# A 32-tile transformer kernel: another candidate list, four score banks, weigh turned round, and a start in an order of its own

## The chip, the cores and the metric

The kernel runs on one core of a Trainium2 chip. The time is device microseconds of one execution. Five engines take part, each with its own list of instructions: PE (matrix products and transposes), DVE and POOL (elementwise work on 128 partitions), ACT (activations and copies) and SP, which here issues all DMAs.

## The reference

For 32 tiles of 128 rows and 128 columns, with a context of the same shape, four stages follow each other, each added to its input:

```python
x = x + L0_xattn(layernorm(x), ctx)   # A: 16 heads of 8, rope, softmax over 128 keys
x = x + L0_ffn(layernorm(x))          # B: product-key experts
x = x + L1_xattn(layernorm(x), ctx)   # C: 16 heads, keys taken with strides 1, 2, 4, 8
x = x + L1_ffn(layernorm(x), rhs)     # D: int8-quantised 128x128 product
```

B has 8 heads. For each row and head there are two sets of 32 similarities. The reference takes the 16 best of each set, adds all pairs of them, and keeps the 16 best sums; these choose 16 of 1024 experts (pairs of keys), and `relu` of the sum weighs `gelu(x_norm . down[e])` ahead of `up[e]`:

```python
s1, i1 = top_k(sim[0], 16); s2, i2 = top_k(sim[1], 16)
all_scores = (s1[..., :, None] + s2[..., None, :]).reshape(B, T, 8, 256)
final_scores, pk = top_k(all_scores, 16)
```

D divides each row by its largest absolute value over 127, rounds, multiplies with the rounded right side, and scales back by both.

## The kernel before

Each engine has one instruction list, written as a loop over steps, `for s in range(STEPS): at(s - k, piece)`. A step works on several tiles at once: stage A on tile s-1, the front of B on s-2, the rest of B on s-3, C on s-4, D on s-5 and s-6. Nothing but this list orders an engine, and engines meet at semaphores `S[...]`, which count tiles or heads. PSUM has eight banks (M0, M1, B0, PT, SC of two, H of two); `freed(...)` waits for the last reader of a bank, named at each use.

Stage A. `stats_a`, `mean_a`, `var_a` (DVE) give mean and variance; POOL raises the variance to -0.5 (`roots_ab`, one row for B of tile t and A of tile t+1); `shift_a` (DVE) and `normalise_a` (ACT) follow. PE transposes and projects, `rotate_a` (DVE, tile name `a_rope`) and `rotated_a` (POOL, `a_qkt`) apply rope. `scores` (line 343) makes 16 heads' scores in two pairs of matmuls into the two banks SC; the second pair waits for the exps of the first. `largest` (DVE) takes row maxima, `exps` (ACT) the exponentials, `weights` (PE) turns them, `take_weights` (ACT) copies, and `weigh` (367) multiplies 128x128 weights with 9 columns of values (8 and a one, for the row's sum). `sums_a` (`a_rec`), `heads_a` (`a_o`) and `output_a` lead to `add_x1` (953, writes x1).

Stage B, on DVE unless said: `top_first` takes the 8 largest of each of the 16 sets of 32 by MAX8, `top_rest` (985) replaces them by a low number, `top_second` (991) takes the next 8. POOL's `candidates` (807) adds 50 pairs, all that can be among the 16 best sums. `pairs_first`, `pairs_rest`, `pairs_second` (997 to 1014) find the 16th largest of these, `threshold` keeps it. POOL's `pair_sums(t, h)` (797) adds all 32x32 pairs of one head, 1024 columns, into one of four slots `b_sum`; `expert_weights(t, h)` (1020) on DVE keeps those above the threshold, `b_w`, eight a step. PE turns and adds them over heads in H (`experts`), `weighted` multiplies with gelu, `feed_forward` and `add_x2` close the stage.

C has the same shape as A, with `strided_rows_c` (ACT) copying the context at three strides for `values_c` (441). `root_c` is a POOL row of its own. D: `shift_d`, `normalise_d` (ACT), `amax_d`, `scale_d`, `inverse_d`, `scaled_d`, `rounded_d` (tile `d_yc`), the bf16 product, `scaled_back_d` (`d_d`), and POOL's `result`, which adds x3.

The setup (weights turned by PE and copied by DVE in eight rounds `turn`/`turned`, `key_weights`, the int8 right side) stands inside step s == 1. SP loads x four tiles deep (`load_x`, 245); the second x goes out after all weights.

Of the kernel before, what the change touches and what calls it, by code (L numbers as in the profile page):

```python
# [6 lines left out]
BF16 = mybir.dt.bfloat16  # L7
# [20 lines left out]
PAIRS = [(0, 1, 16), (1, 1, 8), (2, 1, 5), (3, 1, 4), (4, 1, 3), (5, 3, 2), (8, 8, 1)]  # L28
NCAND = sum(a * b for _, a, b in PAIRS)
# [34 lines left out]
def build(nc, x, ctxt, wq0, wk0, wv0, wo0, norm_w, subq, keys, down, up,  # L64
# [7 lines left out]

    def sofar(t):

        return min(max(t + 1, 0), TILES)

    def freed(eng, *users):

        for signal, per, nth, t in users:
            if 0 <= t < TILES:  # L80
                eng.wait_ge(S[signal], per * t + nth)
                return

    with ExitStack() as stack:
# [1165 lines left out]
```

## Time and profile before

| | us |
|---|---|
| median of 3 runs | 1051.83 |
| lowest and highest | 1051.1, 1057.05 |
| the profiled execution | 1051.88 |
| its span | 1050.1 |
| busy in the span: PE, DVE, POOL, ACT | 963.7, 946.0, 779.8, 714.1 |

The profile is one execution's record, instruction by instruction. A row gives the start, the duration, the line and the operation with the names of its tiles (`out<-in`) and its count; what stands in square brackets is idle time of that engine ahead of the row and what ended it. Busy time counts overlaps once. The granted clock is 1.00 for 2.4 GHz and 0.50 for 1.2.

### The profile page before, as it was taken

Reading aid. Unit: us, or ns where it says so; the run is one execution under the profiler, and the core shown is the slowest. Engines: PE = TensorE matmul, PEld = TensorE weight load, DVE = VectorE, ACT = ScalarE, POOL = GpSimd, SP = SyncE. Lnnn points to the kernel's source line nnn. Section 1 sums busy time; section 2 is a strip of 40 time slices with the busy share of each in tenths; the row PEclk is TensorE's granted clock in tenths of the full one; section 3 lists DMA queues with packets and bytes.
Section 4 is the critical chain, followed back from the end, with each engine's and each line's share of the span. In section 5 each row is a group of like instructions: output and inputs, shape, how many; then the busy total and the mean of one; then the engine's idle time right before and its main releaser. Section 6 shows DMA issues by size and latency. Waiting matters only on the chain.

```text
span 1050.1 us, 24568 instructions
## 1 busy us (share of the span) xinstructions
PE 963.7 (92%) x7049; PEld 797.8 (76%) x7049; DVE 946.0 (90%) x4669; ACT 714.1 (68%) x2306; POOL 779.8 (74%) x655
## 2 busy tenths in 40 slices
PE   5778999999999999999999999999999999999884
PEld 3756778787887787878877878788778787887673
DVE  3259999999999999999999999999999999999983
ACT  2246777777778777777777777777867777778543
POOL 0047777888888878888878888888878888878841
PEclk9559999999999999999999999999999999999995
DMA  5000000000000000000000000000000000000000
GB/s 145 1 6 6 7 7 7 9 6 4 10 9 9 10 8 10 9 2 9 9 9 9 9 9 9 3 9 9 10 8 9 10 8 3 8 2 4 4 3 10
DMA packets 20405, 11.21 MB, mean 11 GB/s; under 512 B 3889, under 2 KB 20017, under 8 KB 20145
## 3 DMA queue, kind: packets, MB, share of 16 engines
q1 hardware_dynamic: 20272, 9.65, 3.3%
q8 instruction: 58, 0.95, 0.4%
q14 instruction: 75, 0.61, 0.2%
HBM read 7.54 MB, written 2.10 MB: 9 GB/s over the span
## 4 chain that ended last, share of the span: by engine, by line
DVE 42%; PE 32%; issue 12%; POOL 8%; ACT 5%; SPq 1%; DMA 1%; DVEq 0%; POOLq 0%; ACTq 0%
DVE b_w L1029 12%; PE PT L374 8%; DVE b_rest L988 7%; PE M L422 5%; DVE b_top L982 5%; DVE b_top L994 4%; POOL ab_r L778 4%; PE M L364 4%; PE SC L350 4%; PE H L412 3%; DVE a_nmax L936 3%; ACT a_p L614 3%; POOL b_sum L801 2%; DVE c_nmax L1067 2%; PE B L364 2%
## 5 line engine op out<-in xcount | busy, mean ns | idle before, releaser
L801 POOL TENSOR_TENSOR b_sum<-b_sim 128x1024 f32<-128x1024 f32 x256 | 483.7, 1910 | 51.5 <-DVE b_w L1029 51.5
L1029 DVE SCALAR_TENSOR_TENSOR b_w<-b_sum,b_thr 128x1024 f32<-128x1024 f32 x256 | 336.6, 1318 | 5.1 <-PE H L412 2.0
L412 PE MATMUL H<-const,b_w 128*128 128x128 f32 x2048 | 282.3, 277 | 3.4 <-DVE b_w L1029 3.0
L412 PEld LDWEIGHTS H<-const,b_w 128*128 128x128 f32 x2048 | 240.5, 146 | 5.0 <-DVE b_w L1029 3.6
L614 ACT ACTIVATE a_p<-SC,a_nmax 128x128 f32<-128x128 f32 x512 | 143.1, 385 | 39.9 <-DVE a_nmax L936 39.7
L374 PEld LDWEIGHTS PT<-a_v,a_pt 128*128 128x128 f32 x1024 | 130.9, 200 | 3.5 <-DVE rhs_row L907 1.0
L374 PE MATMUL PT<-a_v,a_pt 128*128 128x9 f32 x1024 | 132.0, 256 | 0.6 <-DVE rhs_row L907 0.6
L778 POOL TENSOR_TENSOR ab_r<-ab_var,neghalf 128x2 f32<-128x2 f32 (+1 forms) x33 | 53.1, 1609 | 104.2 <-DVE ab_var L970 97.2
L824 POOL TENSOR_TENSOR b_cand<-b_top 128x64 f32<-128x64 f32 (+5 forms) x224 | 120.0, 569 | 3.7 <-DVE b_top L994 3.7
L698 ACT ACTIVATE c_p<-SC,c_nmax 128x128 f32<-128x128 f32 (+3 forms) x512 | 111.3, 360 | 1.9 <-DVE c_nmax L1067 1.9
L576 ACT ACTIVATE a_pt<-M 128x512 f32<-128x512 f32 x96 | 57.9, 603 | 54.2 <-PE M L364 54.2
L936 DVE TENSOR_REDUCE a_nmax<-SC 128x4 f32<-128x512 f32 x128 | 84.5, 681 | 4.9 <-PE SC L350 4.9
L350 PE MATMUL SC<-a_kbd,a_qkt 32*128 32x512 f32 x256 | 74.1, 656 | 15.6 <-ACT a_p L614 12.2
L582 ACT ACT_TABLE_LOAD x64 | 82.1, 1283 | 1.1
L988 DVE MATCH_REPLACE8 b_rest<-b_top,b_sim 128x32 f32<-128x32 f32 x512 | 82.9, 181 | 0.0
L788 POOL TENSOR_TENSOR d_r<-d_r,neghalf 128x1 f32<-128x1 f32 x32 | 42.8, 1337 | 50.6 <-DVE d_r L1099 50.6
L403 PE MATMUL H<-b_xst,down_t 128*128 128x128 f32 x512 | 72.1, 285 | 0.0
L364 PEld LDWEIGHTS M<-const,a_p 128*128 128x128 f32 x384 | 44.7, 151 | 34.1 <-issue 24.3
L422 PE MATMUL M<-up_sb,b_cg 128*128 128x128 f32 x512 | 65.3, 281 | 3.1 <-DVE b_cg L1036 3.1
L364 PE MATMUL M<-const,a_p 128*128 128x128 f32 x384 | 64.5, 292 | 3.9 <-ACT a_p L614 3.9
L576 ACT ACTIVATE a_ot<-PT 128x128 f32<-128x128 f32 x32 | 8.9, 277 | 86.9 <-PE PT L381 86.9
L403 PEld LDWEIGHTS H<-b_xst,down_t 128*128 128x128 f32 x512 | 64.5, 198 | 0.0
(161 smaller groups left out, 1978.1 us busy)
## 6 DMA issues: line engine op xcount, KB each, us to landing
a_x<-in_x_dram SPq DMA_DIRECT2D x32, 64.0 KB, 2.0
out_dram<-d_out SPq DMA_DIRECT2D x32, 64.0 KB, 1.8
a_ctx<-in_ctx_dram SPq DMA_DIRECT2D x64, 8.0 KB, 1.7
a_ctx<-in_ctx_dram SPq DMA_DIRECT2D x32, 32.0 KB, 2.0
raw<-in_L_ffn_wq_dram SPq DMA_DIRECT2D x1, 1024.0 KB, 5.3
a_ctx<-in_ctx_dram SPq DMA_DIRECT2D x32, 16.0 KB, 1.8
raw<-n_L_ffn_expert_down_dram SPq DMA_DIRECT2D x1, 512.0 KB, 6.7
up_sb<-in_L_ffn_expert_up_dram SPq DMA_DIRECT2D x1, 512.0 KB, 5.7
```

The costliest lines, as they stand in the source:

```text
L350: pe.matmul(SC[:, (g % 2) * 512:(g % 2) * 512 + 512], a_qkt[32 * g:32 * g + 32, t % 2, 0:P], a_kbd[32 * g:32 * g + 32, t % 2, :, :], start ...
L364: last = pe.transpose(weights_a_at[g][:, j * P:(j + 1) * P], a_p[:, g, j * P:(j + 1) * P], ident)
L374: last = pe.matmul(heads_a_at[:, h * VW:(h + 1) * VW], a_pt[:, g, j * P:(j + 1) * P], a_v[:, t % 2, h, :], start=True, stop=True)
L403: last = pe.matmul(H[:, c * P:(c + 1) * P], down_t[:, c, :], b_xst[:, t % 2, :], start=True, stop=True)
L412: last = pe.matmul(H[:, c * P:(c + 1) * P], b_w[:, h % NW, c * P:(c + 1) * P], ident, start=(h == 0 and c % 4 == 0), stop=(h == EH - 1), i ...
L422: last = pe.matmul(ffn_at, b_cg[:, t % 2, c * P:(c + 1) * P], up_sb[:, c, :], start=(c == 0), stop=(c == EC - 1))
L614: last = act.activation(a_p[:, g, j * P:(j + 1) * P], SC[:, sc:sc + P], ACT.Exp, bias=a_nmax[:, t % 2, h:h + 1])
L801: pool.tensor_tensor(b_sum[:, h % NS, :].rearrange("p (i j) -> p i j", j=NKEY), b_sim[:, t % 2, 2 * h, :].unsqueeze(2).to_broadcast([P, NK ...
L824: last = pool.tensor_tensor(to, one, two, ALU.add)
L936: dve.tensor_reduce(a_nmax[:, t % 2, GROUP * g:GROUP * (g + 1)], SC[:, (g % 2) * 512:(g % 2) * 512 + 512].rearrange("p (h k) -> p h k", k= ...
L988: last = dve.match_replace(b_rest[:, i, :], b_top[:, i, 0:8], b_sim[:, t % 2, i, :], LOW)
L1029: dve.scalar_tensor_tensor(b_w[:, h % NW, :], b_sum[:, h % NS, :], b_thr[:, t % 2, h:h + 1], b_sum[:, h % NS, :], ALU.is_ge, ALU.mult).the ...
```

## The change

- The candidate list. `top_second` goes, and `top_rest` works on one of the two sets of a head. POOL's candidates become 94 for each head: all 32 of the first set with the best of the second, the best of the first with all that remain of the second, and three blocks of pairs; five adds for seven. `pairs_first`, `pairs_rest` and `pairs_second` run over 94 in place of 50.
- Pair sums. POOL makes seven of a tile's eight; head 5's is made by DVE in its place in `b_w` (`pair_sums_here`).
- Scores. All four matmuls are issued together into SC0, SC1, PT and M1, with no wait for exps. The PSUM banks are shared out anew.
- `weigh` is turned: the values (32 columns, zero beyond the ninth) are the weights, the exponentials move; a head's result lies on 32 partitions. `take_heads_a` (ACT, 128x512) copies, `heads_back_a` (PE, four transposes) turns back.
- Roots. One POOL row of three columns for A, B and C, `roots`, in place of two rows; `abc_var` and `abc_r` hold them.
- C's values by four matmuls with strided weights; `strided_rows_c` goes.
- D. DVE subtracts the mean (`centred_d`), ACT scales and rounds (`scaled_d`), `bounded_d` clips; the right side carries its scale in fp32, and one DVE row reads the product, scales and adds x3 (`result`); POOL's row goes.
- Order. Steps 0 to 4 and the setup are written out, one call after another, on PE, ACT, POOL and DVE; loops begin at s = 5 and end two steps later than before, since later stages lag by one or two steps more. In the written part `freed` takes its wait from `by`.

```diff
-PAIRS = [(0, 1, 16), (1, 1, 8), (2, 1, 5), (3, 1, 4), (4, 1, 3), (5, 3, 2), (8, 8, 1)]
-NCAND = sum(a * b for _, a, b in PAIRS)
+BLOCKS = [(0, 2, 7), (2, 2, 4), (4, 4, 2)]
+NCAND = 2 * NKEY + sum(a * b for _, a, b in BLOCKS)
...
+HERE = (5,)
+THERE = tuple(h for h in range(EH) if h not in HERE)
...
+        scores_a_at = (SC[:, 0:512], SC[:, 512:1024], PT[:, :], M1[:, :])
...
-                if pair == 0:
-                    pe.wait_ge(S["a_kbd_ready"], t + 1)
-                    freed(pe, ("c_exp", 2, 2, t - 3), ("a_exp", GROUPS, 4, t - 1))
-                else:
-                    pe.wait_ge(S["a_exp"], GROUPS * t + 2)
-                for g in (2 * pair, 2 * pair + 1):
-                    pe.matmul(SC[:, (g % 2) * 512:(g % 2) * 512 + 512], a_qkt[32 * g:32 * g + 32, t % 2, 0:P],
...
+                for g in range(GROUPS):
+                    pe.matmul(scores_a_at[g], a_qkt[32 * g:32 * g + 32, t % 2, 0:P],
                               a_kbd[32 * g:32 * g + 32, t % 2, :, :], start=True, stop=True).then_inc(S["a_score"], 1)
...
-                    last = pe.matmul(heads_a_at[:, h * VW:(h + 1) * VW], a_pt[:, g, j * P:(j + 1) * P], a_v[:, t % 2, h, :],
-                                     start=True, stop=True)
+                    last = pe.matmul(heads_a_at[32 * j:32 * j + 32, g * P:(g + 1) * P], a_v[:, t % 2, h, :],
+                                     a_pt[:, g, j * P:(j + 1) * P], start=True, stop=True)
...
-            def root_c(t):
-                pool.wait_ge(S["c_var"], t + 1)
-                pool.tensor_tensor(c_r[:, t % 2, 1:2], c_r[:, t % 2, 0:1], neghalf[:, 0:1], ALU.pow)\
-                    .then_inc(S["c_rstd"], 1)
+                if t + 1 < TILES:
+                    pool.wait_ge(S["a_var"], t + 2)
+                if 0 <= t < TILES:
+                    pool.wait_ge(S["b_var"], t + 1)
+                if t >= 2:
+                    pool.wait_ge(S["c_var"], t - 1)
+                lo, hi = of[0], of[-1] + 1
+                pool.tensor_tensor(abc_r[:, t % 2, lo:hi], abc_var[:, t % 2, lo:hi], neghalf[:, lo:hi], ALU.pow)\
+                    .then_inc(S["abc_rstd"], 1)
...
-                wait(pool, S["b_w_ready"], EH * t + h + 1 - NS)
+                q = k - NS if k >= NS else k - NS + len(THERE)
+                wait(pool, S["b_w_ready"], EH * (t if k >= NS else t - 1) + THERE[q] + 1)
...
+                pool.tensor_tensor(b_cand[:, :, 0:NKEY], sim[:, :, 0, :], top[:, :, 1, 0:1].to_broadcast([P, EH, NKEY]),
+                                   ALU.add)
...
+                pool.wait_ge(S["b_t2"], t + 1)
+                pool.tensor_tensor(b_cand[:, :, NKEY:2 * NKEY], b_rest[:, :, :],
+                                   top[:, :, 0, 0:1].to_broadcast([P, EH, NKEY]), ALU.add).then_inc(S["b_cand_ready"], 1)
...
-                for i in range(2 * EH):
-                    last = dve.match_replace(b_rest[:, i, :], b_top[:, i, 0:8], b_sim[:, t % 2, i, :], LOW)
+                for h in range(EH):
+                    last = dve.match_replace(b_rest[:, h, :], b_top[:, 2 * h + 1, 0:8], b_sim[:, t % 2, 2 * h + 1, :], LOW)
...
+            def pair_sums_here(t, h):
+                dve.wait_ge(S["b_sim_ready"], t + 1)
+                place_of_weights(t, h)
+                dve.tensor_tensor(
+                    b_w[:, h % NW, :].rearrange("p (i j) -> p i j", j=NKEY),
...
+                    ALU.add).then_inc(S["b_here_ready"], 1)
...
+            stats_a(0)
+            stats_a(1)
+            mean_a(0)
+            stats_a(2)
+            var_a(0)
+            shift_a(0)
+            turned(0)
...
```

The order of four places follows, a row being a line, an operation, its tiles and its size. First DVE in a steady step, from the second `expert_weights` on: `ab_var` (before) and `abc_var` (after) are the variances, `a_sh`, `b_sh`, `c_sh` the shifts that need POOL's roots. Before:

```order
L1029 SCALAR_TENSOR_TENSOR b_w<-b_sum,b_thr 128x1024
L1129 TENSOR_SCALAR d_yc<-d_yr 128x128
L970 TENSOR_SCALAR ab_var<-b_mv 128x1
L1029 SCALAR_TENSOR_TENSOR b_w<-b_sum,b_thr 128x1024
L1087 TENSOR_TENSOR x<-M,x 128x128
L1091 BN_STATS d_st<-x 128x6
L925 TENSOR_SCALAR a_sh<-a_mv,ab_r 128x1
L1095 BN_AGGR d_mv<-d_st 128x2
L975 TENSOR_SCALAR b_sh<-b_mv,ab_r 128x1
```

After:

```order
L1157 TENSOR_SCALAR abc_var<-a_mv 128x1
L1303 TENSOR_SCALAR abc_var<-c_mv 128x1
L1207 TENSOR_SCALAR abc_var<-b_mv 128x1
L1371 RECIPROCAL d_s<-d_s 128x1
L1375 TENSOR_SCALAR d_s<-d_s,d_r 128x1
L1307 TENSOR_SCALAR c_sh<-c_mv,abc_r 128x1
L1162 TENSOR_SCALAR a_sh<-a_mv,abc_r 128x1
L1212 TENSOR_SCALAR b_sh<-b_mv,abc_r 128x1
L1278 SCALAR_TENSOR_TENSOR b_w<-b_sum,b_thr 128x1024
L1353 TENSOR_SCALAR d_y<-x,d_mv 128x128
L1278 SCALAR_TENSOR_TENSOR b_w<-b_sum,b_thr 128x1024
L1261 TENSOR_TENSOR b_w<-b_sim 128x1024
```

The three variances stand right ahead of the three shifts now, with two small rows of D between; before, STTs (SCALAR_TENSOR_TENSOR, `expert_weights`) and x3 stood between.

Next POOL in a steady step, from the end of the candidates on; `b_sum` is a pair sum, `c_r`, `ab_r`, `abc_r` and `d_r` are roots. Before:

```order
L801 TENSOR_TENSOR b_sum<-b_sim 128x1024 x4
L783 TENSOR_TENSOR c_r<-c_r,neghalf 128x1
L831 TENSOR_TENSOR d_out<-d_d,x 128x128
L778 TENSOR_TENSOR ab_r<-ab_var,neghalf 128x2
L801 TENSOR_TENSOR b_sum<-b_sim 128x1024
L788 TENSOR_TENSOR d_r<-d_r,neghalf 128x1
L794 TENSOR_TENSOR a_qkt<-a_rope 128x256
L801 TENSOR_TENSOR b_sum<-b_sim 128x1024 x3
L824 TENSOR_TENSOR b_cand<-b_top 128x8x16
```

After:

```order
L1019 TENSOR_TENSOR b_sum<-b_sim 128x1024 x4
L998 TENSOR_TENSOR abc_r<-abc_var,neghalf 128x3
L1009 TENSOR_TENSOR a_qkt<-a_rope 128x256
L1019 TENSOR_TENSOR b_sum<-b_sim 128x1024 x2
L1003 TENSOR_TENSOR d_r<-d_r,neghalf 128x1
L1019 TENSOR_TENSOR b_sum<-b_sim 128x1024
L1030 TENSOR_TENSOR b_cand<-b_sim,b_top 128x8x32
L1037 TENSOR_TENSOR b_cand<-b_top 128x8x14
L1037 TENSOR_TENSOR b_cand<-b_top 128x8x8 x2
L1040 TENSOR_TENSOR b_cand<-b_rest,b_top 128x8x32
```

The sum ahead of the roots is the fourth after the candidates in both; the two roots and the result became one row, and the candidates follow a single sum that stands behind `d_r`.

Third, DVE around rope (`a_rope`) in a steady step, `b_w` being an STT. Before:

```order
L1029 SCALAR_TENSOR_TENSOR b_w<-b_sum,b_thr 128x1024
L1099 TENSOR_SCALAR d_r<-d_mv 128x1
L1029 SCALAR_TENSOR_TENSOR b_w<-b_sum,b_thr 128x1024
L931 TENSOR_TENSOR a_rope<-M,const 128x512
L982 MAX b_top<-b_sim 128x8 x16
L1103 TENSOR_SCALAR d_r<-d_mv,d_r 128x1
L988 MATCH_REPLACE b_rest<-b_top,b_sim 128x32 x16
```

After, from the fifth STT of a tile to the sixth:

```order
L1278 SCALAR_TENSOR_TENSOR b_w<-b_sum,b_thr 128x1024
L1149 BN_STATS a_st<-a_x 128x6
L1348 TENSOR_SCALAR d_r<-d_mv 128x1
L1322 RECIPROCAL c_rec<-B 128x16
L1328 TENSOR_TENSOR c_o<-B,c_rec 128x128
L1387 SCALAR_TENSOR_TENSOR d_out<-M,d_s,x 128x128
L1219 MAX b_top<-b_sim 128x8 x16
L1278 SCALAR_TENSOR_TENSOR b_w<-b_w,b_thr 128x1024
```

Rope and the 16 MAX8 stood next to each other; now an STT, stage A's stats and rows of C and D stand between, and an STT follows the MAX8 at once.

The fourth place is the first rows of DVE in the program. Before:

```order
L854 COPY wt<-M 128x512
L859 COPY swapped<-wt 128x64 x4
L912 BN_STATS a_st<-a_x 128x6
L916 BN_AGGR a_mv<-a_st 128x2
L920 TENSOR_SCALAR ab_var<-a_mv 128x1
L925 TENSOR_SCALAR a_sh<-a_mv,ab_r 128x1
L931 TENSOR_TENSOR a_rope<-M,const 128x512
L865 COPY wt<-H 128x512 x4
L936 TENSOR_REDUCE a_nmax<-SC 128x4 x2
```

After:

```order
L1084 COPY wt<-M 128x512
L1089 COPY swapped<-wt 128x64 x4
L1149 BN_STATS a_st<-a_x 128x6 x2
L1153 BN_AGGR a_mv<-a_st 128x2
L1149 BN_STATS a_st<-a_x 128x6
L1157 TENSOR_SCALAR abc_var<-a_mv 128x1
L1162 TENSOR_SCALAR a_sh<-a_mv,abc_r 128x1
L1103 COPY wt<-H 128x512
L1153 BN_AGGR a_mv<-a_st 128x2
L1103 COPY wt<-H 128x512 x4
```

The stats of the second tile (the other half of x2 in its row) and of the third now stand ahead of the first tile's variance.

## Rows read from the trace of the kernel before

**Rows 1.** Windows: length, busy us of PE, PEld, DVE, ACT, POOL (instructions), TensorE clock

```profile
47.90:137.70 89.80, 73.61 (x473) 59.46 (x474) 71.89 (x377) 51.04 (x155) 57.47 (x50) 0.84 0.02 6
137.70:975.30 837.60, 805.89 (x6106) 669.67 (x6105) 807.57 (x4054) 620.94 (x2016) 684.75 (x559) 0.99 0.03 8
975.30:1050.10 74.80, 51.45 (x331) 41.89 (x330) 50.97 (x199) 31.55 (x106) 34.97 (x32) 0.81 0.02 6
```

**Rows 2.** One line, `add_x1`: duration ns minimum/median/maximum, first and last start

```profile
L956 DVE TENSOR_TENSOR x<-B,a_x x32: 273/275/292, 47.9 to 975.3; 128x128 f32<-128x128 f32 x32
```

**Rows 3.** Timeline of POOL, one step: start, duration, line, operation, idle before

```profile
583.05 1.91 POOL L801 TENSOR_TENSOR b_sum<-b_sim 128x1024 f32<-128x1024 f32 x1 [1.61 <-DVE b_w L1029]
...
588.73 1.68 POOL L778 TENSOR_TENSOR ab_r<-ab_var,neghalf 128x2 f32<-128x2 f32 x1 [1.86 <-DVE ab_var L970]
...
595.41 0.73 POOL L794 TENSOR_TENSOR a_qkt<-a_rope 128x256 f32<-128x256 f32 x1 [0.37 <-DVE a_rope L931]
596.10 5.65 POOL L801 TENSOR_TENSOR b_sum<-b_sim 128x1024 f32<-128x1024 f32 x3
601.70 3.81 POOL L824 TENSOR_TENSOR b_cand<-b_top 128x128 f32<-128x128 f32 x7
...
612.74 1.91 POOL L801 TENSOR_TENSOR b_sum<-b_sim 128x1024 f32<-128x1024 f32 x1 [1.61 <-DVE b_w L1029]
```

**Rows 4.** Timeline of DVE, the same step

```profile
587.17 1.28 DVE L1029 SCALAR_TENSOR_TENSOR b_w<-b_sum,b_thr 128x1024 f32<-128x1024 f32 x1
588.36 0.23 DVE L1129 TENSOR_SCALAR d_yc<-d_yr 128x128 f32<-128x128 f32 x1
...
588.56 1.28 DVE L1029 SCALAR_TENSOR_TENSOR b_w<-b_sum,b_thr 128x1024 f32<-128x1024 f32 x1
...
594.64 0.69 DVE L931 TENSOR_TENSOR a_rope<-M,const 128x512 f32<-128x512 f32 x1
595.25 1.58 DVE L982 MAX8 b_top<-b_sim 128x8 f32<-128x32 f32 x16
...
596.86 0.09 DVE L988 MATCH_VALUE_LOAD b_rest<-b_top,b_sim 128x8 f32 x1
...
599.43 0.69 DVE L936 TENSOR_REDUCE a_nmax<-SC 128x4 f32<-128x512 f32 x1
...
601.51 1.31 DVE L1029 SCALAR_TENSOR_TENSOR b_w<-b_sum,b_thr 128x1024 f32<-128x1024 f32 x1
...
605.55 0.99 DVE L1000 MAX8 b_ctop<-b_cand 128x8 f32<-128x50 f32 x8 [0.63 <-POOL b_cand L824]
...
607.65 0.08 DVE L1006 MATCH_VALUE_LOAD b_crest<-b_ctop,b_cand 128x8 f32 x1
...
609.09 0.68 DVE L1036 TENSOR_TENSOR b_cg<-H,b_g 128x512 f32<-128x512 f32 x1
...
611.37 1.28 DVE L1029 SCALAR_TENSOR_TENSOR b_w<-b_sum,b_thr 128x1024 f32<-128x1024 f32 x1
```

**Rows 5.** Window in a steady stretch where the granted clock falls

```profile
380.40:383.80 3.40, 3.40 (x13) 2.75 (x13) 2.91 (x7) 2.60 (x12) 1.43 (x2) 0.50 0.06 15
```

**Rows 6.** Costliest groups, forms apart: one of POOL's candidate sums

```profile
L824 POOL TENSOR_TENSOR b_cand<-b_top 128x64 f32<-128x64 f32 x64 | 20.4, 318 | 0.0
```

**Rows 7.** Two lines, `expert_weights` and `pair_sums`: duration ns minimum/median/maximum

```profile
L1029 DVE SCALAR_TENSOR_TENSOR b_w<-b_sum,b_thr x256: 1187/1280/2944, 70.6 to 1018.7; 128x1024 f32<-128x1024 f32 x128
...
L801 POOL TENSOR_TENSOR b_sum<-b_sim x256: 1902/1909/1919, 57.2 to 1015.4; 128x1024 f32<-128x1024 f32 x128
```

**Rows 8.** Costliest groups: the matmuls of `weigh`

```profile
L374 PE MATMUL PT<-a_v,a_pt 128*128 128x9 f32 x1024 | 132.0, 256 | 0.6 <-DVE rhs_row L907 0.6
```

**Rows 9.** Timeline of the start, DVE and SP's queue

```profile
8.76 0.15 DVE L920 TENSOR_SCALAR ab_var<-a_mv 128x1 f32<-128x1 f32 x1
...
13.80 0.58 SPq L247 DMA_DIRECT2D a_x<-in_x_dram  x1
```

**Rows 10.** One line, `load_x`: issue to landing

```profile
DMA to landing us min/median/max: 1.8/2.0/5.5
```

More of the change, by code:

```diff
@@ L826, in candidates @@
[L826 to L835 removed]
+                sim = b_sim[:, t % 2, :, :].rearrange("p (h a) k -> p h a k", a=2)
@@ L849, in _ @@
-                at(s - 4, root_d)
         @block.vector
@@ new lines, in _ @@
+            threshold(0)
+            add_x1(1)
+            stats_b(1)
+            var_a(2)
+            mean_b(1)
+            var_b(1)
+            expert_weights(0, 0)
+            shift_b(1)
+            shift_a(2)
+            expert_weights(0, 1)
+            var_a(3)
+            rotate_a(2)
+            expert_weights(0, 2)
+            expert_weights(0, 3)
+            top_first(1)
+            pair_sums_here(0, 5)
+            largest(2, 0)
+            largest(2, 1)
+            largest(2, 2)
@@ new lines, in _ @@
+            expert_weights(0, 4)
+            largest(2, 3)
+            expert_weights(0, 5)
+            expert_weights(0, 6)
+            expert_weights(0, 7)
+            top_rest(1)
+            weighted(0, 0)
+            sums_a(2)
+            heads_a(2)
+            pairs_first(1)
+            weighted(0, 1)
+            pairs_rest(1)
+            add_x1(2)
+            add_x2(0)
+            stats_c(0)
+            pairs_second(1)
+            stats_b(2)
+            mean_c(0)
+            mean_b(2)
@@ new lines, in _ @@
+            threshold(1)
+            var_b(2)
+            var_c(0)
+            shift_a(3)
+            shift_b(2)
+            expert_weights(1, 0)
+            expert_weights(1, 1)
+            shift_c(0)
+            expert_weights(1, 2)
+            rotate_a(3)
+            expert_weights(1, 3)
+            expert_weights(1, 4)
+            pair_sums_here(1, 5)
+            top_first(2)
+            largest(3, 0)
+            largest(3, 1)
+            largest(3, 2)
+            expert_weights(1, 5)
@@ new lines, in _ @@
+            largest(3, 3)
+            top_rest(2)
+            expert_weights(1, 6)
+            largest_c(0)
+            expert_weights(1, 7)
+            pairs_first(2)
+            weighted(1, 0)
+            pairs_rest(2)
+            weighted(1, 1)
+            pairs_second(2)
+            threshold(2)
+            sums_a(3)
+            heads_a(3)
+            expert_weights(2, 0)
+            expert_weights(2, 1)
+            add_x1(3)
+            add_x2(1)
+            mean_a(4)
+            stats_b(3)
@@ L1143, in _ @@
                 at(s - 3, expert_weights, 2)
[L1144 to L1145 removed]
+                at(s - 6, centred_d)
                 at(s - 3, expert_weights, 3)
[L1147 to L1155 removed]
```

971 lines of the change are left out of this document (608 added, 363 removed).

## The prediction

> **What bounds the kernel now.** I read the windows first: between the fourth x1 (137.7 us) and the last (975.3), 837.6 us, PE is busy for 805.9, DVE for 807.6, POOL for 684.8 and ACT for 620.9 [rows 1]. Two engines are nearly full, so the step has to be read from its order. The rows of x1 (`add_x1`) give 31 steps between 47.9 and 975.3, a mean of 29.92 us [rows 2]. A steady step is 29.69, from POOL's pair sum at 583.05 to the same one at 612.74 [rows 3]; in it DVE's timeline shows one idle stretch, 0.63 us, when the first maximum of the candidates waits for POOL [rows 4]. The difference of 0.23 is what some steps lose where TensorE's clock falls to 0.50, as at 380.4 [rows 5]; I leave that in.
>
> POOL is the hidden partner. Its timeline [rows 3] shows 1.9 us pair sums and rows that last longer than their size asks: the candidates' seven sums take 3.81, while a 128x64 sum takes 318 ns [rows 6]. In that stretch DVE has `expert_weights` rows (STT below, 1.2 us from start to start). The spread of these tells the rest [rows 7]: STT has a median of 1280 and a maximum of 2944, pair sums are always 1902 to 1919. A long STT is one that was issued inside a pair sum: the row at 601.51 was issued 0.24 before the last of three sums ended at 601.75, and ended at 602.82, 1.07 after it, and the candidate sum that POOL issued at 601.70 waited for it. So STT and POOL's sums exclude each other, and a step is a round trip: DVE's own rows, plus POOL's, wherever one waits for the other.
>
> The Trainium skill, "SBUF — State Buffer", section "Who interferes with whom", says the same in its words: DVE and GpSimd share one pair of ports as an exclusive lock, whoever issues first holds it for the whole instruction, and the other blocks fully. The trace agrees with that here (2944 against 1280 ns). The rule speaks against this change at one place, the last rival below.
>
> **The change part by part, for one steady step.**
>
> *DVE's list.* `top_rest` does half of its pairs: 16 pairs take 596.86 to 599.43, 2.57 us, so 1.29 goes. `top_second`, 16 MAX8 of 32, goes; its twin took 1.58, 1.49 from start to start. The candidates grow from 50 to 94 wide: a MAX8 of 32 is 93 ns from start to start, of 50 113 (eight in 0.99, of which 0.09 overlaps with the next row), so 1.1 ns for each element and 160 for 94; twice eight cost 0.75 more. A match pair of 50 is 0.18 (607.65 to 609.09 for eight), of 32 0.16, so 0.226 for 94, 0.37 more. Together 1.6 less. The pair sum of head 5 comes to DVE: a 128x1024 row, like STT 1.2 (587.17 to 588.36) [rows 4]; it could lie anywhere between that and POOL's 1.9, and I take the row on the same engine. Stage D and the stats lose and gain small rows (`shift_d` goes, `factor_d` comes, the result is one row instead of two): -0.05. By the difference DVE's own 29.69 - 0.63 = 29.06 become 28.6; added up row by row in the new order (the stretches A to E below: 6.3, 2.6, 1.8, 6.1 and 11.1) they are 27.9, since some rows of before carry short waits in them. I take 28.0, the row-by-row sum.
>
> *POOL.* It loses a pair sum (1.9), one root (c's, now a third column of one root), and the result; the candidates' five sums (256, 112, 64, 64 and 256 elements) cost 2.05 by the 64 row and the 256-element `a_qkt` (0.73) [rows 3, 6].
>
> *The round trip.* Five stretches, from one first maximum of the candidates to the next. (A) Maximum, x3, weighted, eight match pairs, weighted, maximum, reciprocal, threshold, product, up to STT 0: 6.3. (B) STT 0, a small row, STT 1: 2.6. (C) POOL's pair sum 4 cannot run beside STT 1, so it ends 1.75 after it; the joint root of a, b and c comes next. A root that an STT held (588.73, 1.68 long; the STT of 588.56 ended at 589.84) ended 0.57 after it [rows 3, 4]; I take 0.8 for the wider one (0.6 to 1.7). DVE's 14 small rows (two sums and three stats at 0.2 to 0.3, the others below 0.1) end with the last variance at 1.8, so `shift_c` waits: 2.6 in all, 0.7 to 0.9 of it idle. The roots of before stood between STTs that DVE could do meanwhile; this wait is new. Behind `shift_c` on DVE stand `shift_a`, `shift_b` and all STTs; ACT's three normalised tiles wait for these. (D) Three shifts, STT 2, centred, STT 3, head 5's sum, rope (0.6), STT 4: 6.1, with POOL idle. (E) From STT 4's end POOL does `a_qkt` (0.47 left once the lock is free), the sums of heads 6, 7 and 0 (3 x 1.88), root_d (0.5) and the candidates (2.05), 8.7, and STT 5, 6 and 7 each take the lock for 1.0 of its time: 11.7. DVE's rows alone are 11.1, so the candidates' maximum still waits about 0.6. Sum 29.3, against 29.69; with 0.23 for the clock 29.53, and I hold it to ±0.4.
>
> *PE and ACT.* The second pair of scores no longer waits for the exps of the first. `weigh` turns round: 1024 matmuls of 256 ns [rows 8] are 4.1 us in each step's PE rows; the new ones have 32 columns of weights and 128 of data, between a quarter of that (if the four of a group run beside each other) and all of it, and four transposes (1.2) and a 128x512 copy on ACT are added; D's product in fp32 and `values_c` add a little. I count PE at 26 to 29 of 29.5: under the round trip, in the upper half by little. If it is over, DVE waits at `a_rec` or x1 for as long. ACT has 6 us free in each step. These edits are costed at nothing for that cover.
>
> *Head.* The first tile's variance stood at 8.76 [rows 9] and now waits behind the stats of the second and third tile. The second x was issued at 13.80 and landed 5.5 us later, the longest of all 32 [rows 9, 10]; so the variance comes at about 20.6, 12 later. The written-out order gives this back by putting the tile's chain ahead of the rest of the setup (eight turns, the int8 weights) that stood in it: I take the first x1 unchanged, at 47.7 (bounds 42 and 56: the setup's DVE rows ahead of it, or all 12 late). From there to the fourth x1, 89.8 us, DVE is busy for 71.9 [rows 1]: 17.9 us are idle, and the new order can win between none and all; I take 11.7, two thirds, since three steps with the shorter list and no setup come to 26 each. The fourth x1 is at 126.
>
> *Tail.* After the last x1 there were 74.8 us [rows 1], a chain of one tile through B, C and D. It stays: D's chain is longer by a row or two, 75.5.
>
> Sum: 126 + 28 x 29.53 + 75.5 = 1028.3, and the profiled execution's time is 1.8 above its span: 1030. That execution (1051.88) stands at the median (1051.83), so nothing is moved between them.
>
> **The rivals.**
>
> *Faster.* DVE's own 28.0 is the bound and the two new waits (C and E) vanish, because DVE's rows reach POOL's later than I think. 28.23 a step: 126 + 790.4 + 75.5 + 1.8 = 994. For it: POOL idles 0.2 of the time. Against: the rows of C come straight from the order, and the root has nothing behind which it could hide.
>
> *No change.* Head and loop each give less: the first x1 comes late by what the later x wait costs, and a round trip of 29.7 (the candidates' last sum waits for the shortened `top_rest` and STT 6 has the lock first). 137.7 + 28 x 29.9 + 75.5 + 1.8 = 1052; with the half of either gain 1040.
>
> *Slower: a pair sum gets the lock just ahead of an STT.* The place is STT 5. From STT 4's end DVE has stats, a variance, a reciprocal, a product and the result (about 0.9 together) and 16 MAX8 (1.49), so STT 5 is issued 2.4 later. POOL meanwhile does `a_qkt` (0.47) and head 6's sum (1.88), so head 7's sum is issued at 2.35. Whoever is first by a few hundredths decides. If POOL is, STT 5 is held for the rest of a sum, 1.8; then STT 7 falls into the next tile's second sum as well; E becomes 13.8 instead of 11.7, 2.1 a step: 1030 + 28 x 2.05 = 1087. The same mechanism stands at STT 1: POOL's sum 4 is issued 0.09 after STT 0's end (612.65 to 612.74) [rows 3, 4], STT 1 about 0.05 after it (with two small rows between, 0.11: 588.45 to 588.56); if POOL is first, 1.75 a step, 1079. It turns the change into a loss when it happens in four steps of ten or more. For it: the margins are smaller than I can read. Against: at 601.51 an STT that already waited got the lock ahead of POOL's next sum, and both start-ups here lie ahead of the moment at which the lock is needed. The Trainium skill's rule of the same section goes by issue order alone; by it POOL's 2.35 beats 2.4 and the time would be this rival's 1087, while by the row at 601.51 it is open.
>
> **How the numbers follow.** My forecast 0.45 (1016 to 1042, its own range, from the ±0.4 of the round trip and the head's bounds), faster rival 0.13, no change 0.18, lock rival 0.24. From 995 to 1082 they hold eight in ten: left out are half of the faster rival and about half of the lock rival. A measurement of this kernel tells about 1% from no change, 1041 to 1062: faster 0.13 and 0.43 of the forecast, 0.56; within it 0.02 and 0.18, 0.20; slower 0.24.
>
> **What would show it.** Steps of x1 of 29.4 to 29.7 with the fourth x1 near 126; idle of 0.7 to 0.9 before `shift_c`, released by POOL's root, and 0.6 before the candidates' maximum; STT rows still at 1280. Wrong in the faster sense: no idle at `shift_c`. Wrong in the slower one: a second group of STT rows of 2.5 to 3 us, above all heads 1, 5 and 7. Wrong in my cover: DVE idle released by PE at `a_rec` or x1. Wrong at the head: the first x1 past 50.

## The result, and the profile after

| | before | after |
|---|---|---|
| median, us (4 runs each, by turns) | 1054.44 | 1040.56 |
| ratio of the runs | | 0.9858, 95% interval 0.9819 to 0.9897 |
| profiled execution, its span | 1051.88, 1050.1 | 1040.91, 1039.1 |

The change makes the kernel 1.4% faster. The forecast was 1030 with a range of 995 to 1082; the profiled execution is 10.8 above it. First the windows of after, cut as in [rows 1], at the first, the fourth and the last x1 (columns as there):

```profile
43.60:131.85 88.25, 65.25 (x484) 48.84 (x484) 75.25 (x283) 51.17 (x151) 56.33 (x40) 0.86 0.02 6
131.85:959.96 828.11, 752.46 (x6349) 603.38 (x6348) 791.90 (x3176) 633.63 (x1955) 628.46 (x420) 0.99 0.03 8
959.96:1039.10 79.14, 61.42 (x363) 50.55 (x362) 55.86 (x186) 32.70 (x106) 29.48 (x23) 0.75 0.02 7
```

PE's share falls from 96% to 91% in the middle window, DVE keeps its 96%, POOL falls from 82% to 76%. Against before the fourth x1 comes 5.85 us earlier (131.85 for 137.7), the 28 steps take 9.5 less (828.1 for 837.6), and the tail takes 4.3 more (79.1 for 74.8).

The rows of x1, which answer to [rows 2]:

```profile
L1193 DVE TENSOR_TENSOR x<-M,a_x x32: 279/284/292, 43.6 to 960.0; 128x128 f32<-128x128 f32 x32
```

POOL's timeline of one step, which answers to [rows 3] (the step is 29.42 long; most are 29.30 to 29.43):

```profile
635.79 3.02 POOL L1019 TENSOR_TENSOR b_sum<-b_sim 128x1024 f32<-128x1024 f32 x1 [1.99 <-DVE b_w L1278]
638.78 0.86 POOL L998 TENSOR_TENSOR abc_r<-abc_var,neghalf 128x3 f32<-128x3 f32 x1
644.53 1.70 POOL L1009 TENSOR_TENSOR a_qkt<-a_rope 128x256 f32<-128x256 f32 x1 [4.89 <-DVE a_rope L1168]
646.19 4.91 POOL L1019 TENSOR_TENSOR b_sum<-b_sim 128x1024 f32<-128x1024 f32 x2
651.06 0.56 POOL L1003 TENSOR_TENSOR d_r<-d_r,neghalf 128x1 f32<-128x1 f32 x1
651.59 1.91 POOL L1019 TENSOR_TENSOR b_sum<-b_sim 128x1024 f32<-128x1024 f32 x1
...
655.91 0.63 POOL L1040 TENSOR_TENSOR b_cand<-b_rest,b_top 128x256 f32<-128x256 f32 x1
656.49 6.63 POOL L1019 TENSOR_TENSOR b_sum<-b_sim 128x1024 f32<-128x1024 f32 x3
```

And DVE's of the same step, which answers to [rows 4]:

```profile
635.76 1.28 DVE L1278 SCALAR_TENSOR_TENSOR b_w<-b_sum,b_thr 128x1024 f32<-128x1024 f32 x1
...
639.67 0.21 DVE L1307 TENSOR_SCALAR c_sh<-c_mv,abc_r 128x1 f32<-128x1 f32 x1 [0.75 <-POOL abc_r L998]
...
646.56 1.58 DVE L1219 MAX8 b_top<-b_sim 128x8 f32<-128x32 f32 x16
648.06 1.27 DVE L1278 SCALAR_TENSOR_TENSOR b_w<-b_w,b_thr 128x1024 f32<-128x1024 f32 x1
...
653.18 1.39 DVE L1278 SCALAR_TENSOR_TENSOR b_w<-b_sum,b_thr 128x1024 f32<-128x1024 f32 x1
...
655.84 1.78 DVE L1278 SCALAR_TENSOR_TENSOR b_w<-b_sum,b_thr 128x1024 f32<-128x1024 f32 x1
657.54 1.35 DVE L1231 MAX8 b_ctop<-b_cand 128x8 f32<-128x94 f32 x8
```

The reader sees the five stretches here. STT 1 was issued at 635.76 and POOL's fourth sum at 635.79; the sum is 3.02 long, so it waited for the STT. `c_sh` waits 0.75 us for the joint root. STT 5, at 648.06, is 1.27 long although POOL had a sum under way until about 648.1: it got the lock at that sum's end, and the next sum waited (two sums take 4.91 in place of 3.78). STT 7 (655.84) is held for 0.5 by a candidate sum. In 18 other steps STT 7 is not held there, and DVE waits 0.5 for the candidates instead.

Two steps were longer, 31.76 and 33.78. The line of the STTs shows why (duration minimum/median/maximum; the second form is head 5, whose sum DVE makes itself), and the two rows after it are STT 5 and POOL's sums of the first of these steps:

```profile
L1278 DVE SCALAR_TENSOR_TENSOR b_w<-b_sum,b_thr x224: 1269/1277/2952, 66.8 to 1006.6; 128x1024 f32<-128x1024 f32 x112
L1278 DVE SCALAR_TENSOR_TENSOR b_w<-b_w,b_thr x32: 1261/1268/2993, 83.3 to 1000.6; 128x1024 f32<-128x1024 f32 x32
```

```profile
288.57 2.99 DVE L1278 SCALAR_TENSOR_TENSOR b_w<-b_w,b_thr 128x1024 f32<-128x1024 f32 x1
```

```profile
286.71 3.78 POOL L1019 TENSOR_TENSOR b_sum<-b_sim 128x1024 f32<-128x1024 f32 x2
```

Here STT 5 is 2.99 long and POOL's two sums take 3.78, so neither was held: POOL's second sum went first. It happened in two of the 28 steps.

### The profile page after: what moved, and what is told of

Read it like the earlier page. It is cut to its first block, busy times and chain, and to the rows that moved or that the text cites. A ratio compares the mean times of both kernels' runs of the same rounds, so it can differ in the third digit from the quotient of the medians.

```text
span 1039.1 us, 24107 instructions
## 1 busy us (share of the span) xinstructions
PE 901.4 (87%) x7340; PEld 720.1 (69%) x7340; DVE 935.6 (90%) x3675; ACT 728.4 (70%) x2242; POOL 717.5 (69%) x499
## 4 chain that ended last, share of the span: by engine, by line
DVE 46%; POOL 33%; PE 8%; issue 8%; ACT 3%; SPq 1%; DVEq 0%; DMA 0%; POOLq 0%; ACTq 0%
POOL b_sum L1019 20%; DVE b_w L1278 14%; DVE b_crest L1237 5%; DVE b_ctop L1243 4%; DVE b_w L1261 4%; DVE b_ctop L1231 4%; DVE b_cg L1285 3%; POOL b_cand L1040 3%; POOL abc_r L998 3%; POOL b_cand L1030 3%; POOL a_qkt L1009 2%; DVE a_nmax L1173 2%; DVE a_rope L1168 2%; DVE b_top L1219 2%; PE H L460 2%
## 5 line engine op out<-in xcount | busy, mean ns | idle before, releaser
L460 PE MATMUL H<-const,b_w 128*128 128x128 f32 x2048 | 278.3, 280 | 14.1 <-DVE b_w L1278 13.7
L1009 POOL TENSOR_TENSOR a_qkt<-a_rope 128x256 f32<-128x256 f32 x32 | 52.5, 1640 | 151.6 <-DVE a_rope L1168 151.5
L759 ACT ACTIVATE a_p<-SC,a_nmax 128x128 f32<-128x128 f32 x256 | 69.8, 383 | 41.0 <-DVE a_nmax L1173 41.0
L470 PE MATMUL PT<-up_sb,b_cg 128*128 128x128 f32 x512 | 66.2, 283 | 0.0
L998 POOL TENSOR_TENSOR abc_r<-abc_var,neghalf 128x3 f32<-128x3 f32 (+2 forms) x35 | 29.7, 849 | 51.3 <-DVE abc_var L1157 33.7
L470 PEld LDWEIGHTS PT<-up_sb,b_cg 128*128 128x128 f32 x512 | 62.6, 195 | 1.2 <-DVE b_cg L1285 0.2
L1237 DVE MATCH_REPLACE8 b_crest<-b_ctop,b_cand 128x94 f32<-128x94 f32 x256 | 58.1, 238 | 0.0
L750 ACT ACTIVATE a_kbd<-a_qkt,const 128x128 f32<-128x128 f32 x128 | 40.9, 390 | 16.7 <-POOL a_qkt L1009 16.7
L542 PEld LDWEIGHTS B<-c_va,c_pt 128*128 128x128 f32 x256 | 41.9, 195 | 15.1 <-issue 13.9
L1231 DVE MAX8 b_ctop<-b_cand 128x8 f32<-128x94 f32 x256 | 43.4, 240 | 9.6 <-POOL b_cand L1040 9.4
L409 PE MATMUL M<-a_pt,a_v 128*32 128x128 f32 x1024 | 51.5, 287 | 0.1
L1219 DVE MAX8 b_top<-b_sim 128x8 f32<-128x32 f32 x512 | 50.5, 176 | 1.2 <-ACT b_sim L721 1.2
```

What stands on the lines that cost most here:

```text
L460: last = pe.matmul(H[:, c * P:(c + 1) * P], b_w[:, h % NW, c * P:(c + 1) * P], ident, start=(h == 0 and c % 4 == 0), stop=(h == EH - 1), i ...
L470: last = pe.matmul(ffn_at, b_cg[:, t % 2, c * P:(c + 1) * P], up_sb[:, c, :], start=(c == 0), stop=(c == EC - 1))
L759: last = act.activation(a_p[:, g, j * P:(j + 1) * P], scores_a_at[g][:, j * P:(j + 1) * P], ACT.Exp, bias=a_nmax[:, t % 2, h:h + 1])
L1009: pool.tensor_tensor(a_qkt[:, t % 2, :], a_rope[:, t % 2, 0:2 * P], a_rope[:, t % 2, 2 * P:4 * P], ALU.add)\
L1219: last = dve.max(b_top[:, i, 0:8], b_sim[:, t % 2, i, :])
L1231: last = dve.max(b_ctop[:, h, 0:8], b_cand[:, h, :])
```

## The experiments

Theory L: a steady step is a round trip of DVE and POOL over a lock which STTs and POOL's rows hold in turn, and from STT 4 to the candidates POOL sets the pace. Rival D: DVE's own rows are the bound and the lock is a detail. All runs but lists_only edit the changed kernel; each was timed by turns with the kernel before, and the ratios are to that.

| run | median, us | ratio, 95% interval | steady step |
|---|---|---|---|
| late5 | 1114.95 | 1.0564, 1.0493 to 1.0635 | 31.7 and 33.2 by turns |
| early_root | 1031.72 | 0.9784, 0.9731 to 0.9837 | 29.25 |
| eight_sums | 1120.27 | 1.0628, 1.0571 to 1.0686 | 31.7 and 33.2 by turns |
| x_first | 1026.46 | 0.9742, 0.9690 to 0.9795 | 29.4 |
| pe_more | 1040.00 | 0.9902, 0.9872 to 0.9932 | 29.4 |
| lists_only (from before) | 1102.77 | 1.0495, 1.0438 to 1.0552 | 31.04, some 33.1 |
| best | 1024.12 | 0.9754, 0.9710 to 0.9798 | 29.23 |
| best_tail | 1022.51 | 0.9741, 0.9695 to 0.9786 | 29.23 |
| root_d_early | 1010.78 | 0.9608, 0.9568 to 0.9649 | 28.63 |

**late5: STT 5 a little later.**

```diff
+                at(s, mean_a)
+                at(s - 6, amax_d)
                 at(s - 2, top_first)
                 at(s - 3, expert_weights, 5)
...
-                at(s, mean_a)
                 at(s - 1, largest, 3)
-                at(s - 6, amax_d)
```

> The changed kernel with two small DVE rows of the steady loop (the mean of stage A, 0.09 us, and the largest absolute value of D, 0.2 us) moved from behind the STT of head 5 to ahead of the 16 MAX8 of `top_first`. Nothing is added; only STT 5 is issued about 0.3 us later, after POOL's sum of head 7 has begun. Theory L (the lock decides, and DVE wins it at STT 5 by a few hundredths): STT 5 shows 2.5 to 3 us, the steady step goes from 29.4 to 31 to 31.6, the whole from 1040.6 to 1085 to 1102. Rival D (DVE's own rows are the bound and the order of small rows means nothing): step 29.4, whole within 4 us of 1040.6.

Two rows that add up to 0.3 us changed places and nothing else, and the kernel lost 7%. The line of head 5's STT:

```profile
L1278 DVE SCALAR_TENSOR_TENSOR b_w<-b_w,b_thr x32: 1266/2735/2980, 84.3 to 1077.7; 128x1024 f32<-128x1024 f32 x32
```

Its median went from 1268 to 2735, a hold of 1.5 us; with what comes late behind it the step is 2.3 longer, 31.7. Every second step is longer still. Below stand two such steps (columns of the windows as in [rows 1]), then for each of them DVE's maxima of C's scores (`c_nmax`) and STT 7, then a row of PE from the step that follows (a row's bracket is the engine's idle time ahead of it):

```profile
513.97:547.14 33.17, 29.75 (x230) 23.65 (x228) 30.75 (x116) 22.67 (x70) 21.38 (x16) 0.90 0.03 7
547.14:578.86 31.72, 28.20 (x229) 22.63 (x227) 29.49 (x116) 22.70 (x70) 22.32 (x16) 0.95 0.03 8
```

```profile
534.38 1.35 DVE L1316 TENSOR_REDUCE c_nmax<-SC 128x4 f32<-128x512 f32 x4 [1.45 <-PE SC L516]
535.64 2.59 DVE L1278 SCALAR_TENSOR_TENSOR b_w<-b_sum,b_thr 128x1024 f32<-128x1024 f32 x1
...
566.95 1.35 DVE L1316 TENSOR_REDUCE c_nmax<-SC 128x4 f32<-128x512 f32 x4 [0.84 <-PE SC L516]
568.21 1.32 DVE L1278 SCALAR_TENSOR_TENSOR b_w<-b_sum,b_thr 128x1024 f32<-128x1024 f32 x1
```

```profile
596.16 0.74 PE L398 MATMUL M<-const,a_p 128*128 128x128 f32 x4 [2.06 <-ACT c_qt L816]
```

The held STT 5 delays the maxima behind it, PE runs out of work for 2 us in each step, and the granted clock falls to 0.50, the lower level, for some us; its mean is 0.95 in one step and 0.90 in the next. In the longer step C's scores come 0.6 us later (DVE waits 1.45 for them in place of 0.84). STT 7 is then issued inside POOL's second sum and held, 2.59 in place of 1.32. So of the 1.5 us between the two steps only 0.6 goes with the clock directly; the rest comes from a second lost place at the lock. That the lower clock is what makes the scores late is read from the rows, not tried. Theory L holds (31.7), and its top of 1102 was passed because neither part was in it.

In the changed kernel itself both long steps have the same STT 5 (2.99), and the second is 2.0 longer: DVE waits about that much longer for PE's rows in it, with a mean clock of 0.70 in the 17 us that end with the step:

```profile
326.00:343.01 17.01, 16.18 (x113) 12.78 (x114) 14.32 (x62) 10.23 (x35) 10.46 (x9) 0.70 0.00 1
```

**early_root: three DVE rows into the wait for the root.**

```diff
+                at(s - 6, centred_d)
+                at(s, stats_a)
+                at(s - 6, var_d)
                 at(s - 4, shift_c)
...
                 at(s - 3, expert_weights, 2)
-                at(s - 6, centred_d)
...
                 at(s - 3, expert_weights, 4)
-                at(s, stats_a)
-                at(s - 6, var_d)
```

> The changed kernel with three DVE rows of the steady loop (`centred_d`, `stats_a`, `var_d`, 0.45 us together) moved into the 0.75 us in which DVE waits for POOL's joint root, ahead of `shift_c`. Theory L (from STT 4 on POOL's sums set the pace, so that only `centred_d`, 0.19, which stood between STT 2 and STT 3, counts): wait at `shift_c` 0.3, step 29.2, whole about 1035. Rival D (DVE's rows are the bound throughout): all 0.45 counts, step 28.95, whole about 1028.

The step is 29.25, L's figure to 0.05: of 0.45 us that moved, 0.17 counted. The whole, 1031.7, is 3 us under L's 1035. The waits of DVE (total, times, longest) say where the rest went:

```profile
DVE b_ctop L1231 <- POOL b_cand L1040: 13.1, 25, 0.5
...
DVE c_sh L1307 <- POOL abc_r L998: 9.9, 30, 0.9
```

The wait at `c_sh` fell from 0.75 to 0.33 a step, and the candidates' maximum now waits 0.5 in 25 steps: earlier DVE rows do not bring POOL's sums forward. STT 5 is also issued about 0.25 us further ahead of POOL's next sum, and no steady step lost the tie: of the 9 us between the two profiled executions that is the larger part.

**eight_sums: head 5's sum back on POOL** (`HERE = ()`, `pair_sums(·, 5)` ahead of `pair_sums(·, 6)`, `pair_sums_here` gone).

> The changed kernel with head 5's pair sum back on POOL (all eight there). Theory L: DVE loses 1.2 us where POOL is idle anyway, POOL gains 1.9 in the stretch from STT 4 to the candidates, where it sets the pace: step 29.4 - 1.2 + 1.9 = 30.1, or more where an STT is held; whole 1060 or above. Rival D (DVE is the bound): 29.4 - 1.2 = 28.2, whole about 1007.

Right in sign, wrong in size: 31.7 and 33.2 instead of 30.1. The size left out what the shift did to the ties. STT 5 and STT 7 of one step:

```profile
532.37 2.92 DVE L1281 SCALAR_TENSOR_TENSOR b_w<-b_sum,b_thr 128x1024 f32<-128x1024 f32 x1
...
542.79 2.65 DVE L1281 SCALAR_TENSOR_TENSOR b_w<-b_sum,b_thr 128x1024 f32<-128x1024 f32 x1
```

STT 5 is held in each step. STT 7 is held for more than 1 us in every second step, the 33.2 ones, where C's scores come 0.65 later, as in late5. Moving a sum of 1.9 us off POOL is worth 8% here, the ties included.

**x_first: the first tile ahead of the second x.**

```diff
             stats_a(0)
-            stats_a(1)
             mean_a(0)
-            stats_a(2)
             var_a(0)
...
             rotate_a(0)
+            stats_a(1)
+            mean_a(1)
+            stats_a(2)
```

> The changed kernel with DVE's first rows in another order: mean, variance and shift of the first tile ahead of the stats of the second and third, which follow the first rope. Theory L with the wait for the second x as the head's price: the variance at 9 instead of 19.9, the first x1 at 37 to 39 instead of 43.6, the whole 4 to 6 us less, about 1035. Rival (the turned weights set the first tile's chain): first x1 within 1.5 us of 43.6, whole within 3 us of 1040.6.

The first x1 came at 33.59, 10 us earlier than in after, more than either side expected. DVE's rows: variance, rope and x1 of the first tile:

```profile
8.85 0.15 DVE L1157 TENSOR_SCALAR abc_var<-a_mv 128x1 f32<-128x1 f32 x1
...
17.49 0.69 DVE L1168 TENSOR_TENSOR a_rope<-M,const 128x512 f32<-128x512 f32 x1 [0.20 <-PE M L362]
...
33.59 0.29 DVE L1193 TENSOR_TENSOR x<-M,a_x 128x128 f32<-128x128 f32 x1 [1.58 <-PE M L428]
```

In after the same variance stood at 19.91. So the wait for the second x cost 10 of the 11 us by which it delayed the variance; the setup hid one. Of the 14.6 us between the two profiled executions 9.3 are there at the fourth x1 (122.6 for 131.85), 7.1 come from the loop, where this execution lost no tie (whether by the edit or by chance is not shown), and the tail gives 1.8 back.

**pe_more: a load for PE.**

```diff
-                pe.matmul(keys_c_at, wt[:, WK1, :], xct[:, t % NXCT, P:2 * P], start=True, stop=True).then_inc(S["c_kproj"], 1)
+                for _ in range(6):
+                    last = pe.matmul(keys_c_at, wt[:, WK1, :], xct[:, t % NXCT, P:2 * P], start=True, stop=True)
+                last.then_inc(S["c_kproj"], 1)
```

> The changed kernel with the matmul of `keys_c` issued six times into the same place instead of once: about 1.2 us more of PE in each step, nothing else. Theory L (DVE and POOL by turns set the pace; PE is busy 26.7 of 29.4): step unchanged within 0.15, whole within 4 us of 1040.6. Rival P (PE is close enough to the end that its load shows): step 30 or more, whole 1060 or above.

PE went from 26.7 to 27.7 us of a step, and the step stayed:

```profile
458.80:488.20 29.40, 27.71 (x237) 22.48 (x237) 28.36 (x115) 22.77 (x71) 22.54 (x16) 1.00 0.03 8
```

That the whole stayed too is partly luck: the fourth x1 came at 134.86, 3.0 later than in after, and the tail was 1.8 longer, while no tie was lost in the loop, which took 5.1 less (823.0 for 828.1). So the steady step has 1 us of PE to spare. Whether PE's relief (805.9 us in the 28 steps before [rows 1], 752.5 after) gained anything is not shown: this run puts less than half of it back, and no run takes back the four score banks or the turned `weigh`. The turned `weigh` is cheap: the row below counts 51.5 us, overlaps counted once, for 1024 matmuls of 287 ns, against 132.0 for 1024 of 256 in [rows 8], so more of them overlap.

```profile
L409 PE MATMUL M<-a_pt,a_v 128*32 128x128 f32 x1024 | 51.5, 287 | 0.1
```

**lists_only: the list alone, in the kernel before** (the new `candidates`, `top_rest` on one half, `top_second` gone, 94 wide).

> The kernel before with only the shorter candidate list (8 best of each half, 94 candidates, five sums), everything else and the order as before. Theory L: DVE's 1.6 us less brings its STT 6 and 7 into POOL's three sums, which held no STT before; they are held to a sum's end, the candidates come no earlier, and the 94-wide rows cost 0.75 behind them: step 29.7 to 30.7, whole 1050 to 1085. Rival D (the list's 1.6 us are DVE's and count): step 28.2, whole about 1003.

The part of the change that takes 1.6 us from DVE makes the kernel before 5% slower. One step, STT 6 of DVE, then POOL's three sums:

```profile
629.79 3.05 DVE L1021 SCALAR_TENSOR_TENSOR b_w<-b_sum,b_thr 128x1024 f32<-128x1024 f32 x1
```

```profile
626.11 5.65 POOL L802 TENSOR_TENSOR b_sum<-b_sim 128x1024 f32<-128x1024 f32 x3
```

STT 6 now falls into the second of three sums and is held until the third ends, 3.05 in place of 1.31 [rows 4]: it was issued about 0.1 us before the second sum's end and POOL's third went first all the same. The step is 31.04, a little above L's 30.7. Eight of the 28 lose 2 us or more beyond that, and the whole, 1102.8, lies above L's 1085.

**best and best_tail.** The first joins early_root and x_first. In the second, the step with the last tile's STT 7 issues it ahead of `largest_c`:

```diff
+                if s == TILES + 2:
+                    at(s - 3, expert_weights, 7)
                 at(s - 4, largest_c)
-                at(s - 3, expert_weights, 7)
+                if s != TILES + 2:
+                    at(s - 3, expert_weights, 7)
```

> The changed kernel with both edits that won: `centred_d`, `stats_a` and `var_d` inside the wait for the root, and the first tile's mean, variance and shift ahead of the second tile's stats. Theory L: the two lie in different stretches and add up: step 29.25, first x1 at 33 to 34, whole 1019 to 1023. Rival: they interact in the written-out steps, and the whole stays near the better one, 1026.

> As the run that joins both edits, and in the one step that holds the last tile's STT 7 that STT is issued ahead of `largest_c`, which waits 2 us for PE's scores there. Theory L: the last x2 comes 2 to 3 us earlier and with it the end: whole 2 to 3 us under the joined run's. Rival (PE's lists set the end): no difference, within 1 us.

In the rows the two edits add up (first x1 33.2, step 29.23); the median is 1.1 above the expected stretch, the profiled execution (1022.06) inside it. In time they do not: the medians fall by 8.8 and 14.1 singly and by 16.4 together, since either alone already kept the two ties that the changed kernel lost. By its ratio, 0.9754, best cannot be told from x_first, 0.9742. The tail's edit missed: the last x2 came 0.7 earlier (991.6 for 992.3), not 2 to 3, and the two intervals lie on each other. What bounds the last x2 instead was not followed up.

**root_d_early: 0.55 us less on POOL in the stretch that it sets.**

```diff
-                at(s - 7, root_d)
...
                     roots(s - 2)
+                at(s - 6, root_d)
```

> As the run before it (both winning edits and the last STT 7 ahead), with POOL's root for stage D (0.55 us) moved from between the sums of head 7 and head 0 to right behind the joint root, where POOL waits for rope. Theory L (from STT 4 to the candidates POOL sets the pace): about 0.5 us leaves that stretch, 0.1 to 0.2 come back as a held STT 2; the candidates' wait goes, step 28.8 to 29.0 instead of 29.23, whole 1010 to 1016. Rival (DVE sets the pace there too): step within 0.1 of 29.23, whole within 3 us of 1022.5.

```profile
581.82 0.87 POOL L998 TENSOR_TENSOR abc_r<-abc_var,neghalf 128x3 f32<-128x3 f32 x1
582.65 0.56 POOL L1003 TENSOR_TENSOR d_r<-d_r,neghalf 128x1 f32<-128x1 f32 x1
587.56 1.70 POOL L1009 TENSOR_TENSOR a_qkt<-a_rope 128x256 f32<-128x256 f32 x1 [4.35 <-DVE a_rope L1168]
589.22 6.63 POOL L1019 TENSOR_TENSOR b_sum<-b_sim 128x1024 f32<-128x1024 f32 x3
```

The root stands behind the joint root (582.65), where POOL waits for rope; POOL's three sums follow each other without it. The step is 28.63: 0.6 for 0.55 moved, since no STT was held for it and the candidates' wait is gone from DVE's waits. At 1010.8 this is the fastest version, 3.9% under before; it combines the change with four moves of small rows. That the whole lies in the expected stretch is luck in part. The 28 steps took 16.2 less than in best_tail, more than L expected, but the time from the last x1 to the end grew from 79.7 to 87.6, with a mean clock of 0.68 for 0.76:

```profile
923.61:1011.20 87.59, 67.91 (x363) 55.31 (x362) 58.74 (x186) 32.95 (x106) 33.08 (x23) 0.68 0.02 6
```

What the moved root does to the last steps was not followed up.

## Why the prediction was right or wrong

*The round trip: right, to 0.1.* Stretch by stretch the step of 29.42 is as worked out (29.3): the wait at `shift_c` 0.75 (0.7 to 0.9), stretch E 11.9 (11.7) with the 0.5 either at STT 7 or at the candidates (0.6), STTs of 1270 where none is late. The step of early_root came out as the round trip said, those of root_d_early and late5 within 0.2 of it. That DVE's 28.0 alone is the bound, the faster rival, fell with early_root. The "no change" rival named 1040 for half of either gain, and that is the time measured, but not by its mechanism: the first x1 came early, not late, and the round trip was 29.4, not 29.7. No run takes back the joint root, the four score banks, the turned `weigh`, the strided weights or D's rows one at a time, so what each is worth by itself is not shown.

*The lock: right as a mechanism, wrong as an all-or-nothing rival.* STT 1 and STT 5 were ties, as the prediction said, and DVE won them nearly always; two steps lost the second. The price of 2.05 a step, for STT 5 and STT 7 together, was 2.3 for STT 5 (31.7 against 29.4) and 3.8 in the steps that hold STT 7 as well (33.2). The rival would have come true with two rows in other places.

*The clock: the term of 0.23 was right in the mean by luck, and wrong in cause.* I had carried the dips of before over. In the changed kernel they come with a lost tie: the two long steps together cost 6.7 us, which is 0.24 over 28 steps. The loop's mean was 29.57, forecast 29.53; in x_first, which lost no tie, it was 29.32.

*The head: the step that failed.* "I take 11.7, two thirds" of DVE's idle time should have brought the fourth x1 to 126; it came at 131.85. The first x1 was 4 us better than taken (43.6 for 47.7), but the last interval of the three was 37.3 where I had taken 26. DVE's rows of the start (the wait for the second x, the first tile's variance behind it, then three held rows of the last written-out step):

```profile
18.81 0.29 DVE L1149 BATCH_NORM_STATS2 a_st<-a_x 128x6 f32<-128x128 f32 x1 [10.52 <-DMA a_x<-in_x_dram]
...
19.91 0.14 DVE L1157 TENSOR_SCALAR abc_var<-a_mv 128x1 f32<-128x1 f32 x1
...
101.09 2.81 DVE L1278 SCALAR_TENSOR_TENSOR b_w<-b_sum,b_thr 128x1024 f32<-128x1024 f32 x1
...
107.28 2.93 DVE L1261 TENSOR_TENSOR b_w<-b_sim 128x1024 f32<-128x1024 f32 x1
...
120.48 2.84 DVE L1278 SCALAR_TENSOR_TENSOR b_w<-b_sum,b_thr 128x1024 f32<-128x1024 f32 x1
```

That step holds three rows of 2.8 to 2.9, about 1.5 too long each: the very mechanism that I priced for the loop alone stands in the steps whose order is written out. The holds are 4.8 of the 11 us by which the interval is longer than taken; DVE is busy for 35.0 of its 37.3 us, so the rest is mostly DVE's own rows, nearly those of a full step. From the first to the fourth x1 DVE's idle time did fall, from 17.9 to 13.0, but its busy time grew from 71.9 to 75.3: the idle time of [rows 1] was the wrong thing to share out. And "the first x1 unchanged" hid that the wait for the second x still cost 10 us; only x_first showed it.

*The tail: "it stays", 75.5, was 79.1.* The last steps have no rope, so POOL does not wait for it and starts its sums right behind the root, ahead of STT 2 and STT 3. DVE's rows, then POOL's two sums of the first pair:

```profile
962.77 2.68 DVE L1278 SCALAR_TENSOR_TENSOR b_w<-b_sum,b_thr 128x1024 f32<-128x1024 f32 x1
...
965.57 2.95 DVE L1278 SCALAR_TENSOR_TENSOR b_w<-b_sum,b_thr 128x1024 f32<-128x1024 f32 x1
...
991.66 2.80 DVE L1278 SCALAR_TENSOR_TENSOR b_w<-b_sum,b_thr 128x1024 f32<-128x1024 f32 x1
...
994.58 2.95 DVE L1278 SCALAR_TENSOR_TENSOR b_w<-b_sum,b_thr 128x1024 f32<-128x1024 f32 x1
```

```profile
962.46 1.91 POOL L1019 TENSOR_TENSOR b_sum<-b_sim 128x1024 f32<-128x1024 f32 x1
965.53 1.91 POOL L1019 TENSOR_TENSOR b_sum<-b_sim 128x1024 f32<-128x1024 f32 x1 [1.16 <-DVE b_w L1278]
```

Four STTs are held for 1.4 to 1.7 us there, 6 us in all. They are not the whole of the lost 4.3: the tail of before holds two STTs as well, for 1.6 to 1.7 each (the 2944 of [rows 7] is one), so the holds account for about 3. The mean clock is 0.75 against 0.81 [rows 1]. How the rest divides is not shown.

Head 5.85, loop 1.3 and tail 3.6 make up the 10.8 by which the profiled execution lies above the forecast.

## What to carry to other kernels

Where two engines exclude each other, a step is a round trip: add up the stretches in which each sets the pace, and count a shortened list only where its engine does. Then look at every place where both ask within a tenth of a microsecond: 0.3 us of harmless rows in another place cost 7% here, and the remedy is distance, not speed. The same count is due for the first and last steps, where the order that kept them apart is not there.

## What was not expected of the hardware

A waiting STT does not always get the lock at the end of a sum. In the changed kernel's steady step it was issued some 0.04 us before the sum's end and won in nearly every step; in lists_only it was issued about 0.1 before and POOL's next sum went first in nearly every step. Which one wins is not read from the start in the record. The distance that is safe can be read: where POOL's next row was already issued, an STT that had waited 0.1 us or more for the end of a pair sum got the lock in all 493 cases of the eleven traces, and of 116 that had waited less, 37 lost. The Trainium skill, "SBUF — State Buffer", section "Who interferes with whom", lets whoever issues first hold the ports; the exclusion agrees with the rows shown here, but in lists_only the STT (629.79) was issued ahead of POOL's third sum and lost. And a hold of 1.5 to 2 us on DVE costs more than itself when PE runs dry behind it: the granted clock then falls to 0.50 for some us. That went with 2.0 us in the second long step of the changed kernel, and with 0.6 us in every second step of late5, where it also cost STT 7 its place.
